# Layer 3 head attention: scores and exponentials in PSUM, the sum over keys on TensorE

**Profiler page.** One profiled execution on the slowest core, in us unless ns is written; L12 is line 12 of the kernel. 1 busy time (PEld: TensorE's weight loads), 2 busy tenths in 40 slices (PEclk: granted clock), 3 DMA queues, 4 the chain that ended last, 5 costly groups with the idle time before them and its releaser, 6 DMA issues. The chain is left out here.

```text
span 1376.8 us, 12877 instructions
## 1 busy us (share of the span) xinstructions
PE 852.1 (62%) x3686; PEld 628.2 (46%) x3686; DVE 914.1 (66%) x1856; ACT 633.1 (46%) x1249; POOL 767.7 (56%) x594
## 2 busy tenths in 40 slices
PE   3904358885389989971702831110233999999994
PEld 1303347774347757750302520000232677777773
DVE  2795468886458858887797149999745545555554
ACT  3744433333457767745203441000142566666664
POOL 1043235553439969964202048888424377777784
PEclk9955579998569989995855875555555799999997
DMA  4000000000100000000000000000010100000001
GB/s 149 1 0 1 0 0 1 1 1 1 62 0 2 0 1 1 1 1 0 0 0 0 1 0 0 0 0 0 1 46 0 47 0 24 24 24 23 2 0 31
DMA packets 8982, 15.39 MB, mean 11 GB/s; under 512 B 457, under 2 KB 6609, under 8 KB 8785
## 3 DMA queue, kind: packets, MB, share of 16 engines
q1 hardware_dynamic: 8624, 10.50, 2.4%
q10 hardware_dynamic: 288, 4.09, 0.7%
HBM read 13.53 MB, written 1.05 MB: 11 GB/s over the span
## 5 line engine op out<-in xcount | busy, mean ns | idle before, releaser
L207 POOL TENSOR_TENSOR RSTD<-VPE,MHALF 128x4 f32<-128x4 f32 x72 | 82.7, 1148 | 277.1 <-DVE VPE L161 277.1
L1771 POOL TENSOR_TENSOR x_GS<-x_GF,x_GS 128x512 fp32r<-128x512 f32 x128 | 173.5, 1362 | 85.8 <-ACT x_GS L1749 83.0
L1208 POOL TENSOR_TENSOR m_HS<-m_HF,m_HS 128x512 fp32r<-128x512 f32 x128 | 189.2, 1504 | 27.3 <-DVE m_HF L1219 26.3
L1708 PE MATMUL PS<-x_NS,x_WU 128*128 128x512 f32 x768 | 190.0, 403 | 0.0
L1787 DVE SCALAR_TENSOR_TENSOR x_GF<-PS,W,x_GE 128x512 f32<-128x512 f32 x128 | 95.5, 750 | 103.8 <-ACT x_GE L1741 103.8
L1708 PEld LDWEIGHTS PS<-x_NS,x_WU 128*128 128x128 f32 x768 | 146.2, 191 | 31.6 <-DVE x_GF L1787 2.2
L243 PE MATMUL PS<-W,XN 128*128 128x128 f32 x128 | 34.1, 420 | 183.2 <-ACT XN L228 93.1
L1166 PE MATMUL PS<-m_NS,m_WU 128*128 128x512 f32 x384 | 116.0, 440 | 0.0
L243 PEld LDWEIGHTS PS<-W,XN 128*128 128x128 f32 x128 | 22.4, 212 | 193.1 <-ACT XN L228 182.6
L1178 PE MATMUL PS<-m_HS,m_WD 128*128 128x512 f32 x384 | 99.6, 395 | 2.7 <-issue 2.7
L1741 ACT ACTIVATE x_GE<-PS,W 128x512 f32<-128x512 f32 x128 | 87.9, 687 | 19.5 <-PE PS L1708 19.3
(11 more groups left out here) (357 smaller groups left out, 2000.0 us busy)
## 6 DMA issues: line engine op xcount, KB each, us to landing
x_W<-in_l3w SPq DMA_DIRECT2D x8, 512.0 KB, 3.6
W<-in_pack ACTq DMA_DIRECT2D x1, 3415.5 KB
m_W<-in_l1w SPq DMA_DIRECT2D x2, 1024.0 KB, 8.0
x_W<-in_l3w SPq DMA_DIRECT2D x8, 256.0 KB, 3.9
X<-in_x SPq DMA_DIRECT2D x4, 256.0 KB, 13.7
out<-X SPq DMA_DIRECT2D x4, 256.0 KB, 2.3
W<-in_pack ACTq DMA_DIRECT2D x1, 576.0 KB, 4.5
W2S<-in_b2s SPq DMA_DIRECT2D x1, 8.0 KB
```

The source lines that it names most:

```text
L207: c.nc.gpsimd.tensor_tensor(c.RSTD[:, sl, :], c.VPE[:, sl, :], c.MHALF[:, 0:GT], ALU.pow).then_inc(c.rstd_ready, 1)
L1208: nc.gpsimd.tensor_tensor(HS[i % 3][:, 1, k, :], HF[i % 3][:, k, :], HS[i % 3][:, 0, k, :].bitcast(F32), ALU.subtract).then_inc(low_ready, 1)
L1708: last = nc.tensor.matmul(PS[XB[q % 3] + half][:, :], WU[e % 2][:, a, F3 * half + P * k:F3 * half + P * k + P], NS[:, b, GW * g:GW * g + G ...
L1771: nc.gpsimd.tensor_tensor(GS[i % 2][:, 1, k, :], GF[p % 4][:, :], GS[i % 2][:, 0, k, :].bitcast(F32), ALU.subtract).then_inc(gl_ready, 1)
```

**Timings so far.**

| what | value |
|---|---|
| time, three executions | 1374.76, 1375.1, 1378.35 us (median 1375.1) |
| span of the profiled execution | 1376.8 us |
| busy over the span | PE 62%, DVE 66%, ACT 46%, POOL 56% |
| mean granted TensorE clock | 0.780 |
| the head-attention loop | 827 to 985 us of the span |
| busy in those 158 us | DVE 155.1, POOL 133.0, PE 19.8, ACT 13.4 us; granted clock 0.50 |

**Computes.**

```python
def _L3_attn_ref(x, Wq, Wk, Wv, Wo, bo):
    N_HEADS = 16
    N, S, D = x.shape
    H = N_HEADS
    hd = D // H
    q = (x @ Wq.T).reshape(N, S, H, hd).transpose(0, 2, 1, 3)
    k = (x @ Wk.T).reshape(N, S, H, hd).transpose(0, 2, 1, 3)
    v = (x @ Wv.T).reshape(N, S, H, hd).transpose(0, 2, 1, 3)
    att = jnp.einsum('nqhd,nkhd->nhqk', q, k)
    att = jax.nn.softmax(att / jnp.sqrt(jnp.asarray(hd, x.dtype)), axis=3)
    out = jnp.einsum('nhqk,nkhd->nqhd', att, v).reshape(N, S, D)
    return out @ Wo.T + bo
```

**Patch.** The scores and the exponentials live in PSUM banks instead of SBUF. VectorE makes all the weighted values, laid out with the key outermost. TensorE sums them over the 16 keys by 16 accumulating float32 products with the identity, one iteration behind, and VectorE scales the sum out of PSUM. GpSimd keeps only the q by k products. The transposes after the loop alternate between two banks instead of four.

```diff
--- before.py
+++ after.py
@@ -1433,35 +1433,43 @@
         two = lambda n_, s: [sb(f"{n_}{i}", s) for i in range(2)]
         OUT = sb("OUT", [P, NH, M, HD])
         QKV, PR = [sb(f"QKV{i}", [P, 3, NH, HD]) for i in range(3)], two("PR", [P, NH, NH, HD])
-        SCR, E, PV = two("SCR", [P, NH, NH]), two("E", [P, NH, NH]), two("PV", [P, NH, HD, NH])
-        VH = NH // 2
-
-        def weighted(engine, q, a, b):
-
-            return engine.tensor_tensor(PV[q % 2][:, a:b, :, :],
-                                        E[q % 2][:, a:b, :].unsqueeze(2).to_broadcast([P, b - a, HD, NH]),
-                                        QKV[q % 3][:, 2, :, :].rearrange("p k d -> p d k").unsqueeze(1)
-                                        .to_broadcast([P, b - a, HD, NH]), ALU.mult)
-
+        PV = two("PV", [P, NH, NH, HD])
+        SCR = [PS[6 + i][:, 0:NH * NH].rearrange("p (h k) -> p h k", h=NH) for i in range(2)]
+        EB = [PS[2 + i][:, 0:NH * NH].rearrange("p (h k) -> p h k", h=NH) for i in range(2)]
+        SUMS = [PS[4 + i][:, 0:D].rearrange("p (h d) -> p h d", h=NH) for i in range(2)]
         MX, SM = sb("MX", [P, NH]), sb("SM", [P, NH])
-        (made, copied, prod_ready, prod_read, scr_ready, e_ready, e_read, done, turned, ot_copied,
-         pv_ready) = (
-            sem(n_) for n_ in ("made", "copied", "prod_ready", "prod_read", "scr_ready", "e_ready", "e_read", "done",
-                               "turned", "ot_copied", "pv_ready"))
+        (made, copied, prod_ready, prod_read, scr_ready, e_ready, pv_ready, summed, done, turned, ot_copied) = (
+            sem(n_) for n_ in ("made", "copied", "prod_ready", "prod_read", "scr_ready", "e_ready", "pv_ready",
+                               "summed", "done", "turned", "ot_copied"))
         over = lambda a: a.unsqueeze(2).to_broadcast([P, NH, NH])
         with nc.Block() as block:
             @block.tensor
             def _(pe):
-                for m in range(M):
+                def project(m):
                     if m >= 2:
                         pe.wait_ge(copied, m - 1)
                     nc.tensor.matmul(PS[m % 2][:, 0:3 * D], NTM[:, m, :, :], w("wq3", 0, 3 * D),
                                      start=True, stop=True).then_inc(made, 1)
+
+                project(0)
+                for m in range(M + 2):
+                    if m + 1 < M:
+                        project(m + 1)
+                    if m >= 2:
+                        q = m - 2
+                        pe.wait_ge(pv_ready, q + 1)
+                        if q >= 2:
+                            pe.wait_ge(done, q - 1)
+                        for k in range(NH):
+                            last = nc.tensor.matmul(PS[4 + q % 2][:, 0:D], w("ident"),
+                                                    PV[q % 2][:, k, :, :].rearrange("p h d -> p (h d)"),
+                                                    start=(k == 0), stop=(k == NH - 1))
+                        last.then_inc(summed, 1)
                 pe.wait_ge(done, M)
                 for h in range(NH):
-                    if h >= 4:
-                        pe.wait_ge(ot_copied, h - 3)
-                    nc.tensor.transpose(PS[2 + h % 4][:, 0:P], OUT[:, h, :, :].rearrange("p m d -> p (m d)"), w("ident"))\
+                    if h >= 2:
+                        pe.wait_ge(ot_copied, h - 1)
+                    nc.tensor.transpose(PS[6 + h % 2][:, 0:P], OUT[:, h, :, :].rearrange("p m d -> p (m d)"), w("ident"))\
                         .then_inc(turned, 1)
 
             @block.scalar
@@ -1471,67 +1479,65 @@
                         act.wait_ge(made, m + 1)
                         if m >= 3:
                             act.wait_ge(prod_ready, m - 2)
-                            act.wait_ge(e_read, m - 2)
+                            act.wait_ge(pv_ready, m - 2)
                         nc.scalar.activation(QKV[m % 3][:, :, :, :].rearrange("p k h d -> p (k h d)"),
                                              PS[m % 2][:, 0:3 * D], ACT.Copy).then_inc(copied, 1)
                     if m:
                         q = m - 1
                         act.wait_ge(scr_ready, q + 1)
                         if q >= 2:
-                            act.wait_ge(e_read, q - 1)
-                        nc.scalar.activation(E[q % 2][:, :, :], SCR[q % 2][:, :, :], ACT.Exp, scale=HD ** -0.5)\
+                            act.wait_ge(pv_ready, q - 1)
+                        nc.scalar.activation(EB[q % 2], SCR[q % 2], ACT.Exp, scale=HD ** -0.5)\
                             .then_inc(e_ready, 1)
                 for h in range(NH):
                     act.wait_ge(turned, h + 1)
                     nc.scalar.activation(OT[:, :].rearrange("c (b x) -> c b x", b=B)[:, :, R * h:R * h + R],
-                                         PS[2 + h % 4][:, 0:P].rearrange("c (b r) -> c b r", b=B), ACT.Copy)\
+                                         PS[6 + h % 2][:, 0:P].rearrange("c (b r) -> c b r", b=B), ACT.Copy)\
                         .then_inc(ot_copied, 1)
 
             @block.gpsimd
             def _(pool):
-                for m in range(M + 1):
-                    if m < M:
-                        qkv = QKV[m % 3]
-                        pool.wait_ge(copied, m + 1)
-                        if m >= 2:
-                            pool.wait_ge(prod_read, m - 1)
-                        nc.gpsimd.tensor_tensor(PR[m % 2][:, :, :, :],
-                                                qkv[:, 0, :, :].unsqueeze(2).to_broadcast([P, NH, NH, HD]),
-                                                qkv[:, 1, :, :].unsqueeze(1).to_broadcast([P, NH, NH, HD]), ALU.mult)\
-                            .then_inc(prod_ready, 1)
-                    if m:
-                        q = m - 1
-                        pool.wait_ge(e_ready, q + 1)
-                        if q >= 2:
-                            pool.wait_ge(e_read, q - 1)
-                        weighted(nc.gpsimd, q, VH, NH).then_inc(pv_ready, 1)
+                for m in range(M):
+                    qkv = QKV[m % 3]
+                    pool.wait_ge(copied, m + 1)
+                    if m >= 2:
+                        pool.wait_ge(prod_read, m - 1)
+                    nc.gpsimd.tensor_tensor(PR[m % 2][:, :, :, :],
+                                            qkv[:, 0, :, :].unsqueeze(2).to_broadcast([P, NH, NH, HD]),
+                                            qkv[:, 1, :, :].unsqueeze(1).to_broadcast([P, NH, NH, HD]), ALU.mult)\
+                        .then_inc(prod_ready, 1)
 
             @block.vector
             def _(v):
                 tt = nc.vector.tensor_tensor
-                for m in range(M + 1):
+                for m in range(M + 2):
                     if m < M:
                         s = m % 2
                         v.wait_ge(prod_ready, m + 1)
                         if m >= 2:
                             v.wait_ge(e_ready, m - 1)
-                        nc.vector.reduce_sum(SCR[s][:, :, :], PR[s][:, :, :, :], axis=AX.X).then_inc(prod_read, 1)
+                        nc.vector.reduce_sum(SCR[s], PR[s][:, :, :, :], axis=AX.X).then_inc(prod_read, 1)
                         v.wait_ge(prod_read, m + 1)
-                        dve.link(v, nc.vector.reduce_max(MX[:, :], SCR[s][:, :, :], axis=AX.X))
-                        tt(SCR[s][:, :, :], SCR[s][:, :, :], over(MX[:, :]), ALU.subtract).then_inc(scr_ready, 1)
-                    if m:
+                        dve.link(v, nc.vector.reduce_max(MX[:, :], SCR[s], axis=AX.X))
+                        tt(SCR[s], SCR[s], over(MX[:, :]), ALU.subtract).then_inc(scr_ready, 1)
+                    if m >= 2:
+                        q = m - 2
+                        v.wait_ge(summed, q + 1)
+                        tt(OUT[:, :, q, :], SUMS[q % 2], SM[:, :].unsqueeze(2).to_broadcast([P, NH, HD]),
+                           ALU.mult).then_inc(done, 1)
+                    if 1 <= m <= M:
                         q, s = m - 1, (m - 1) % 2
                         v.wait_ge(e_ready, q + 1)
+                        if q >= 2:
+                            v.wait_ge(summed, q - 1)
+                        tt(PV[s][:, :, :, :],
+                           EB[s].rearrange("p h k -> p k h").unsqueeze(3).to_broadcast([P, NH, NH, HD]),
+                           QKV[q % 3][:, 2, :, :].unsqueeze(2).to_broadcast([P, NH, NH, HD]), ALU.mult)\
+                            .then_inc(pv_ready, 1)
                         if q:
                             v.wait_ge(done, q)
-                        dve.link(v, nc.vector.reduce_sum(SM[:, :], E[s][:, :, :], axis=AX.X))
-                        dve.link(v, weighted(nc.vector, q, 0, VH))
-                        v.wait_ge(pv_ready, q + 1)
-                        nc.vector.reduce_sum(OUT[:, :, q, :], PV[s][:, :, :, :], axis=AX.X).then_inc(e_read, 1)
+                        dve.link(v, nc.vector.reduce_sum(SM[:, :], EB[s], axis=AX.X))
```

(3 more changed lines are left out.)

**After the run.** Change in run time: -3.0%.

The changed kernel takes 1337.02 us (median of 4 runs, 1331.95 to 1337.65) beside 1376.59 us of the kernel before in 4 runs: a ratio of 0.9701 with a 95% interval of 0.968 to 0.9722, some 41 us by the ratio (0.0299 x 1376.6); the two medians lie 39.6 us apart. The profiled execution of the changed kernel took 1331.95 us and has a span of 1330.2 us.

What follows compares the result with a forecast made beforehand. VectorE's chain paced the head-attention loop at 10.1 us; afterwards multiply, sums and scaling at 6.8. Saving 16 x (10.1 - 6.8) = 53 us, less about 4, 3 and 2, nets 44: 1331 us, 8 in 10 between 1314 and 1354.

Steps and rivals of the forecast that it cites:

- The multiply: Head-attention loop: VectorE's one multiply of 2,048 elements was to take 2.3 to 3.0 us, counted as 2.5 per iteration.
- the transposes: After the head-attention loop: using two banks instead of four was to cost about 2 us.
- The subtraction's wait: Head-attention loop: VectorE's subtraction lasts 2.27 us only until GpSimd's product ends; in PSUM about 0.4, saving about 1.7 per iteration.
- a full gain: Follow-up forecast, scores alone in PSUM: if the subtraction's wait were everything, iterations fall to 8.3 us, the kernel to about 1347.
- the old rate: Adverse case: the multiply stays at 2.00 us per 1,024 elements, giving 8.3 us an iteration and about 1355 us.
- GpSimd's relief: Rival explanation in the follow-up runs: the gain comes from freeing GpSimd of its half of the multiply; no chance given.
- the loop of multiply, sums and scaling: Head-attention path through VectorE and TensorE, forecast at 2.5 + 3.5 + 0.3 + about 0.5 of handovers = 6.8 us per iteration.
- The low clock: Strongest adverse case: TensorE's clock stays low, the loop through it takes 10.2 us, the kernel about 1382 us.
- the new work would itself raise the clock: Head-attention loop: TensorE, busy some 85% of the time at low clock, was expected to reach full clock after a few iterations.
- The longer drain: End of the head-attention loop: a longer drain was to cost about 4 us.
- the clock's 3 us: Head-attention loop: the first iterations at TensorE's low clock were to cost about 3 us.

**Why the prediction was right.**

The forecast was 1331 us, 8 times in 10 between 1314 and 1354, and a gain of 44 us from the kernel's 1375. Measured were 1337.0 us beside 1376.6, a ratio of 0.9701 (0.968 to 0.9722).

**The main cause.** VectorE paced the loop with a chain of 10.12 us per 128 tokens, and the change took 3.85 us from an ordinary iteration of it. The subtraction of the maximum fell from 2.27 us to 0.43, since with the scores in PSUM it no longer waits for GpSimd's product. The sum over keys (2.29 us) went to TensorE. The multiply grew only from 2.00 to 2.28 us though it makes twice the elements. That would leave 6.27 us. The iteration takes 6.42, because another loop now ends last by some 0.14 us: VectorE's multiply (2.28), TensorE's sums (3.84) and VectorE's scaling (0.29). From the first sum of scores to the last scaling the stage fell from 162.6 to 118.9 us, by 43.7, of which the transposes through two banks took back 1.9. The 2.29 us of the sum over keys were not tried in a run of their own; their share is read from VectorE's chain.

**The subtraction's wait** was read rightly from its end, 0.29 us after the end of GpSimd's product. With the scores alone put back in SBUF the changed kernel took 1360.8 us, and the subtraction 2.04. PSUM itself is not what is faster: in the last iteration of the kernel before, with no product left for GpSimd, the subtraction took 0.43 us from SBUF too (at 974.21 us). With the scores alone moved to PSUM, the kernel before took 1368.3 us and not the 1347 of a full gain (16 x 1.8 us): VectorE's half multiply, still with two SBUF inputs, ran into GpSimd's product in its place and grew from 2.00 to 3.05 us. So the wait is lost because all of VectorE's operations with two tensors now have one in PSUM. The Trainium skill states this rule in "SBUF — State Buffer", section "SBUF: two separate sides": the port pair that VectorE and GpSimd share is an exclusive lock for the whole instruction, taken by a VectorE operation with two SBUF inputs against a GpSimd operation that reads SBUF. The traces agree, with 2.27 and 2.04 us against 0.43.

**The multiply** was forecast at 2.3 to 3.0 us, or 4.0 at the old rate. It took 2.28, for its new layout: with the keys innermost again it took 3.81 us though one operand stayed in PSUM. The same page of the Trainium skill, section "Door 1: The DMA port swizzle", says that SBUF accesses which cross to a new 16-byte line each time pay a penalty. The old read of v stepped by 8 float32 elements (32 bytes), and the measured rates are in line with it, though the reading of the exponentials changed as well and no run parts the two.

**GpSimd's relief** is not the cause. When VectorE made all weighted values in the kernel before and GpSimd none, the kernel took 1409.9 us: GpSimd idled 7.49 us an iteration and the iteration grew to 11.96 us. The new pace needs the relief all the same. GpSimd's product takes 4.47 us, and its half of the multiply took 4.49 us in an ordinary iteration and 2.81 in the shortest one (at 827.77 us), so with both, 7.28 us at least, it could not keep 6.42 us.

**The pace and the clock.** I forecast that the loop of multiply, sums and scaling through TensorE would end last, at 2.5 + 3.5 + 0.3 + 0.5 = 6.8 us. It does, at 2.28 + 3.84 + 0.29 us and almost no handovers, 6.42 us: the sums were priced 0.3 us too low and the rest 0.7 too high. The low clock was the strongest risk, with 10.2 us for this loop. The idea that the new work would itself raise the clock was right. The first sum took 5.86 us (granted clock 0.64 in it), the second 3.84 (1.00). But I put the loss at 3 us, all of it in the first iterations. There it was 2.0 us (one step of 8.43), and later falls of the clock that I had not foreseen added 6.4: in four more of the 15 steps the clock fell in or around the sums, and these steps took 7.93 to 8.05 us. With six products put in TensorE's gap of 1.83 us before each sum, these four slow steps went away and the 15 steps took 98.4 us instead of 104.7. The Trainium skill, "TensorE: Matmul & The Clock Gate", section "HAM oscillation — how this bites in real kernels", describes a loop in which the wait between bursts of products lets the clock fall back in each round. These runs agree in kind and not in number: here it fell in about one round of four, and after gaps of 1.83 us.

**The ends.** The longer drain was priced at 4 us and the transposes at 2. The transposes cost 6.2 - 4.3 = 1.9 us. The time from the last multiply to the last scaling is 6.6 us (929.68 to 936.26) instead of 4.8 (980.37 to 985.17), 1.8 us more. With the clock's 3 us taken off too, the stage was forecast to save 53 - 4 - 3 = 46 us, and it saved 43.7. That these are close is in part luck, for larger errors nearly cancel. The shorter iteration gave 15 x 0.38 = 5.7 us more, and the drain cost 2.2 us less. The clock took 5.4 us more. The other 5.7 us were lost in the count: the forecast took 16 steps of 10.1 us, where there are 15 from the first multiply to the last, and the kernel before needed 980.37 - 831.23 = 149.1 us for them and not 15 x 10.1, since its last two are 8.28 and 5.37 us long (its first is 13.95). The way from the first sum of scores to the first multiply was 1.1 us shorter than before (7.57 and 8.66 us).

**What to carry to other kernels.**

When a small VectorE operation with two SBUF inputs takes several times what its size asks for and ends just after a GpSimd operation, it is waiting; put an operand of it in PSUM, and of every other such operation beside it, or the wait only moves. A sum over an outer index can go to TensorE as accumulating products with the identity, if the layout gives both engines contiguous inner runs, and its cost is to be taken at both clocks, since the work itself changes the clock. Where a loop through two engines ends last, as the 6.42 us of multiply, sums and scaling do here beside some 6.28 us of VectorE's own chain, a short fall of the clock is felt in full (1.63 us for 1.62).

**What the runs showed of the hardware that I had not expected.**

- TensorE's read of a float32 moving operand at a step of 16 elements: 16 accumulating 128x128 products took 7.2 to 7.3 us, at a granted clock of 0.76 as at 0.57; with contiguous reads they took 3.84 us at full clock. The layout cost more on TensorE (3.4 us) than on VectorE (1.5 us).
- The clock fell for parts of the sums in a loop in which TensorE was busy 74.93 of 105 us with gaps of 1.83 us before the sums, and stayed up when 84.65 of 95 us were busy and the gap was 0.49 us (granted clock 0.90 and 0.97).
- More work on TensorE, of no use to anyone, made the loop 6.3 us shorter.
